# Moving a shared expert from the routing stage into the expert loop of a two-layer kernel

## The chip, the cores and the metric

The kernel runs on one core of one Trainium2 chip. The metric is the device time of one execution, in microseconds. The time before is 2304.41 us, the median of 3 runs (2302.79 to 2309.20).

## The reference, cut to what matters

Two transformer layers with adaptive layer norms over x of shape (2, 1024, 256). The first three parts (attention, a small feed-forward, a second attention) are untouched by the change. The last part is a mixture of experts over the 2048 tokens `xf`:

```python
scores = softmax(xf @ gate_w.T)                       # 64 experts
gate_vals, idx = top_k(scores, 6)
pos = (cumsum(onehot(idx), axis=0) - 1)[...]          # place of a choice within its expert
buf[fe, pos] = token (dropped where pos >= 128)       # 128 slots for each expert
h = silu(xe @ w1) * (xe @ w3);  ye = h @ w2           # xe = the rows in buf
routed = sum over the 6 choices of gate_val * ye[expert, pos]
z = silu(xf @ sw1.T) * (xf @ sw3.T) @ sw2.T           # shared expert, 352 wide (padded to 384)
x = x + gb * (routed + z)
```

## The kernel before

Each engine has its own program (one block per engine); they meet at semaphores, so each engine's queue is in order. Tokens are 16 tiles of 128 (`NT = 16`), u = t % 2 picks one of two buffers. All matmuls on float32 data are two records each in the trace.

**Routing stage, one tile at a time.** VectorE makes the normalised rows `xn` of tile t + 2 (L910) at the head of its work on tile t; before that it waits until GpSimd has made the modulated rows of tile t from the same buffer (`rows`, L1157 to L1159; the semaphore starts at 2). TensorE turns tile t + 1 (L420), ScalarE copies it out with scale and shift (L820), TensorE makes the router's logits (L630) and the shared expert's up products (L636, 12 products of 128 columns, 24 records). VectorE takes the negated maximum (L1102), ScalarE the exponentials (L832), VectorE the reciprocal of the sum (L1104), the probabilities (L1106), the eight largest (L1109), their indices (L1112) and the one-hots of the six choices (L1119, `oh`, 128x6x64 in bf16); it adds the six up to a mask (L1123). Then it does the shared expert's gating (L1130, L1132). For tile t - 1 it then turns counts into positions: TensorE multiplies the mask with a triangle of ones and the sum of all earlier masks with ones (L611, L612), VectorE picks the six positions (L1137, L1139) and makes them one-hot (L1142); then it updates the sum of masks (L1155), and adds the slot table of tile t - 2 (L1149), which TensorE made from one-hot positions and values (L620, 12 records). TensorE's last work of a tile is the shared expert's down product of tile t - 1 (L603, 6 records of 256 columns), which ScalarE copies out (L826).

GpSimd's program for tile t is, in this order: wait until the row store of tile t - 2 has landed, rows times scale (L1357), plus shift (L1360); wait for the one-hots; the values (L1366, 128x768). SyncE stores the rows (L357). SyncE's queue has ahead of the first of these stores the weights of eight experts (L346, L347) and the zero fill of the two sums in memory (L352).

**Expert loop, 64 experts.** TensorE does for expert e: up products (L683), the turn of the gathered rows of expert e + 1 (L673), the down product of expert e - 1 (L690, and L691 with the 48 remaining rows). GpSimd issues the gather of expert e + 4 (L1374) into one of four buffers and the scatter with add of expert e (L1381), which waits for the scatter of expert e - 2 to the same sum. ScalarE does two tanh, the copy of the turned rows and the scaled copy of the output; VectorE four short products. SyncE loads the weights of eight experts ahead. Before expert 0, VectorE multiplies the shared expert's output with its gate and adds it into X (L1192, L1194, two each, 2048 elements). After the loop it does the same with the two sums.

The functions as they stand before:

## Time and profile before

| | |
|---|---|
| median of 3 runs | 2304.41 us |
| the profiled execution | 2302.47 us |
| its span | 2299.7 us |
| busy: TensorE, VectorE, ScalarE, GpSimd | 89%, 49%, 40%, 43% |
| mean granted TensorE clock | 0.962 of 2.4 GHz |
| the routing stage begins (memset L1346) | 1904.80 us |
| first gather (end of the routing stage) | 2047.28 us |
| last scatter issued | 2270.52 us |
| data moved by DMA | 86.74 MB, mean 38 GB/s |

The span goes from the first to the last instruction of the profiled execution; its own time is 2.77 us longer, and it lies 1.94 us under the median of the runs. The last two stages are 395 of 2300 us, so the shares of the whole span tell little of them: they have to be read from stretches of the timeline.

### The profile page before, as it was taken

What the parts mean: (1) busy time and instruction counts of PE and PEld (TensorE: products, weight loads), DVE (VectorE), ACT (ScalarE), POOL (GpSimd) and SP (SyncE); (2) the same over time, 40 slices, a digit from 0 to 9 for tenths busy, and PEclk for the clock granted to TensorE, in tenths of its full rate; (3) what the DMA queues carried; (4) which work ended last, traced back from release to release, by engine and by line L of the source; (5) the groups of instructions that cost most, each with busy time, mean ns of one, the idle gap of its engine ahead of it and who ended that gap; (6) DMA issues with size and microseconds to landing.
All of it is one profiled execution on the core that took longest, in us unless ns stands there. A gap on an engine that the chain in (4) does not pass through costs nothing.

```text
span 2299.7 us, 31452 instructions
## 1 busy us (share of the span) xinstructions
PE 2053.6 (89%) x9648; PEld 1285.3 (56%) x9648; DVE 1129.4 (49%) x2584; ACT 914.6 (40%) x2179; POOL 995.9 (43%) x841
## 2 busy tenths in 40 slices
PE   8799999999999999996689989989999996878884
PEld 5555555555555555554455555555555556866662
DVE  4633433343333334445665655646556565873334
ACT  2143433434343434344544444444444442223331
POOL 1244444454545454502355434444354502447773
PEclk9799999999999999998799999999999998999997
DMA  6000000000000000000000000000000005019996
GB/s 223 10 1 0 22 1 2 0 21 1 2 1 21 1 1 1 28 1 0 0 1 1 1 2 1 1 2 1 1 1 1 14 1 176 18 56 235 245 245 172
DMA packets 47411, 86.74 MB, mean 38 GB/s; under 512 B 7729, under 2 KB 34353, under 8 KB 46641
## 3 DMA queue, kind: packets, MB, share of 16 engines
q1 hardware_dynamic: 34992, 68.26, 8.7%
q0 software_dynamic: 12288, 16.79, 4.5%
q8 instruction: 76, 1.25, 0.2%
q14 instruction: 55, 0.44, 0.1%
HBM read 67.86 MB, written 17.17 MB: 37 GB/s over the span
## 4 chain that ended last, share of the span: by engine, by line
PE 68%; issue 10%; DVE 8%; POOL 5%; DMA 4%; ACT 4%; SPq 1%; DVEq 1%; ACTq 0%; POOLq 0%
PE sco L467 19%; PE ps L508 11%; PE ps L519 10%; PE ps L542 7%; PE ps L452 6%; PE ps L523 6%; DMA routed_sum<-big,toku 3%; PE ps L454 2%; POOL routed_sum L1381 2%; ACT big L743 2%; PE ps L428 2%; POOL big L1374 2%; PE ps L531 1%; DVE Ss L938 1%; PE sco L636 1%
## 5 line engine op out<-in xcount | busy, mean ns | idle before, releaser
L1269 POOL TENSOR_TENSOR rtv<-big,att 128x512 f32<-128x512 f32 (+1 forms) x134 | 170.8, 1274 | 707.1 <-ACT big L749 694.3
L508 PEld LDWEIGHTS ps<-ident,big 128*128 128x128 f32 x2304 | 272.9, 141 | 208.8 <-issue 122.6
L508 PE MATMUL ps<-ident,big 128*128 128x128 f32 x2304 | 333.4, 276 | 33.1 <-ACT big L743 30.1
L743 ACT ACTIVATE big<-rtv,nmax 128x128 f32<-128x128 f32 (+7 forms) x256 | 197.9, 773 | 330.7 <-DVE nmax L938 329.5
L963 DVE COPY PTs<-ps 128x512 f32<-128x512 f32 x216 | 147.7, 684 | 369.3 <-PE ps L508 369.3
L467 PE MATMUL sco<-hT,big 128*128 128x512 f32 (+3 forms) x768 | 304.5, 508 | 16.5 <-issue 16.1
L519 PE MATMUL ps<-PTs,att 128*128 128x512 f32 x576 | 294.7, 593 | 0.0
L938 DVE CUSTOM_DVE_ANT_0 Ss<-sco,rtv 128x128 f32<-128x128 f32 (+7 forms) x256 | 192.3, 751 | 157.1 <-PE sco L467 135.9
L761 ACT ACTIVATE PTs<-ps 128x512 f32<-128x512 f32 x216 | 128.4, 595 | 289.6 <-PE ps L508 289.6
L743 ACT ACTIVATE big<-Ss,nmax 128x128 f32<-128x128 f32 (+7 forms) x256 | 197.2, 770 | 107.9 <-DVE nmax L938 107.9
L938 DVE CUSTOM_DVE_ANT_0 rtv<-sco,rtv 128x128 f32<-128x128 f32 (+7 forms) x256 | 191.7, 749 | 70.9 <-PE sco L467 68.5
L467 PEld LDWEIGHTS sco<-hT,big 128*128 128x128 f32 x768 | 136.7, 195 | 141.8 <-issue 126.1
L467 PE MATMUL sco<-big 128*128 128x512 f32 (+3 forms) x512 | 192.8, 481 | 15.1 <-issue 14.3
L542 PE MATMUL ps<-att,OTs 128*128 128x256 f32 x768 | 188.1, 381 | 11.9 <-DVE OTs L968 11.9
L1275 POOL TENSOR_TENSOR big<-rtv 128x512 f32<-128x512 f32 (+1 forms) x134 | 171.3, 1278 | 10.5
L1273 POOL TENSOR_TENSOR rtv<-big,att 64x512 f32<-64x512 f32 (+1 forms) x134 | 171.0, 1276 | 10.5
L1271 POOL TENSOR_TENSOR rtv<-big,att 64x512 f32<-64x512 f32 (+1 forms) x134 | 170.7, 1274 | 10.5
L467 PEld LDWEIGHTS sco<-big 128*128 128x128 f32 x512 | 97.1, 194 | 120.8 <-issue 115.8
L452 PE MATMUL ps<-hT,att 128*128 128x512 f32 x308 | 147.4, 601 | 9.1 <-ACT Rs L765 7.6
L542 PEld LDWEIGHTS ps<-att,OTs 128*128 128x128 f32 x768 | 135.9, 190 | 34.9 <-issue 21.7
L968 DVE TENSOR_TENSOR OTs<-ps,Rs 128x512 f32<-128x512 f32 (+1 forms) x128 | 71.4, 558 | 145.3 <-PE ps L519 71.7
L749 ACT ACTIVATE big<-ps 128x512 f32<-128x512 f32 x134 | 79.4, 593 | 147.6 <-PE ps L452 125.3
(204 smaller groups left out, 2939.2 us busy)
## 6 DMA issues: line engine op xcount, KB each, us to landing
att<-in_we SPq DMA_DIRECT2D x64, 496.0 KB
routed_sum<-big SPq DMA_DIRECT2D x2, 2176.0 KB, 16.2
vbig<-routed_sum SPq DMA_DIRECT2D x8, 512.0 KB
big<-in_wmod SPq DMA_DIRECT2D x2, 1536.0 KB, 8.5
att<-in_we SPq DMA_DIRECT2D x64, 48.0 KB
att<-in_wq SPq DMA_DIRECT2D x4, 640.0 KB, 4.4
h_rows<-big SPq DMA_DIRECT2D x17, 128.0 KB, 1.7
X<-in_x SPq DMA_DIRECT2D x1, 2048.0 KB, 12.1
```

Of the source, the lines that this page charges most:

```text
L452: last = mm(o, WQ[:, k, m, :], hT[:, k, cols], start=(k == 0), stop=(k == KT - 1))
L467: last = mm(o[:, c0:c1], QT[:, j, i * P:(i + 1) * P], k_rhs, start=True, stop=True)
L508: last_ = tr(ptp[c % 2][:, h * P:(h + 1) * P], Pr[:, i % 2, h, j * P:(j + 1) * P], ident[:])
L519: last_ = mm(OTp[:, :], Vs[:, j, :], PT[0][c % 2], start=(j == 0), stop=(j == i))
L542: last_ = mm(mis[:, 0:M], OTs[:, h * P:(h + 1) * P], WO[:, h, :], start=(h == 0), stop=(h == nh - 1))
L743: af(Pr[:, i % 2, j, 0:(i + 1) * P], Ss[c % 2][:, 0:(i + 1) * P], ACT.Exp, scale=-1.0, bias=nmax[:, c % 2:c % 2 + 1], accum_out=rsum[:, i ...
L938: ve.tensor_tensor_reduce(Ss[c % 2][:, 0:w], sco[c % 2][:, 0:w], causal[:, T - w:T], -1.0, 3.0e38, ALU.add, ALU.min, nmax[:, c % 2:c % 2 + ...
L963: ve.tensor_copy(PT[L][c % len(PT[L])], ptp[1][:, :]).then_inc(s["ptV"], 1)
L1269: gp.tensor_tensor(r[lo:P, 0, :], q[lo:P], rope[lo:P, 0, w], ALU.mult).then_inc(s["ropem"], 1)
L1271: gp.tensor_tensor(r[lo:mid, 1, :], q[mid:P], rope[mid:P, 1, w], ALU.mult).then_inc(s["ropem"], 1)
L1273: gp.tensor_tensor(r[mid:P, 1, :], q[lo:mid], rope[lo:mid, 1, w], ALU.mult).then_inc(s["ropem"], 1)
L1275: gp.tensor_tensor(q[lo:P], r[lo:P, 0, :], r[lo:P, 1, :], ALU.add).then_inc(s["qk"], 1)
```

## The change

The shared expert leaves the routing stage. It is computed in 20 units, one after every third expert's work (experts 2, 5, ... 59): for each block of 512 tokens three "U" units (128 of the 384 inner columns: four products of 512 columns on TensorE, one tanh on ScalarE, two products on VectorE) and two "Z" units (256 tokens each: six products of 256 columns on TensorE, gate and add into X on VectorE). The turned rows go straight to `hT` for all tokens instead of to a buffer of two tiles. All loops of both stages are written out instead of looped.

In the routing stage the mask and its sum go: positions come from the six one-hots themselves (6 + 6 short bf16 products on TensorE in place of 1 + 1), and GpSimd keeps the running sum of one-hots (128x384 bf16) as a new operation at the end of its work on a tile, for tiles 1 to 14. The eight largest are taken from the exponentials, before the reciprocal; the slot tables are summed by TensorE in its accumulator over all tiles, and VectorE copies them once at the end. Nothing changes in SyncE's queue, in GpSimd's gathers and scatters, or in what an expert does.

```diff
+        shared_units = [(k, b, j) for b in range(4) for k, j in (("U", 0), ("U", 1), ("U", 2), ("Z", 0), ("Z", 1))]
+        unit_of = {2 + 3 * n: unit for n, unit in enumerate(shared_units)}
...
+            def positions(t):
+                pe.wait_ge(s_oh, t + 1)
                 pe.wait_ge(s_po, t + 1)
-                mm(posb[:, 0:E], trib[:], mask[:, u, :], start=True, stop=False)
-                mm(posb[:, 0:E], onesb[:], seen[:, u, :], start=False, stop=True).then_inc(s_pos, 1)
+                for k in range(TOPK):
+                    last = mm(posb[:, 0:E], trib[:], oh[:, t % 4, k, :], start=(k == 0), stop=(t == 0 and k == TOPK - 1))
+                if t >= 2:
+                    pe.wait_ge(s_seen, t - 1)
+                if t:
+                    earlier = oh[:, 0] if t == 1 else seen[:, t % 2]
+                    for k in range(TOPK):
+                        last = mm(posb[:, 0:E], onesb[:], earlier[:, k, :], start=False, stop=(k == TOPK - 1))
+                last.then_inc(s_pos, 1)
...
-                pe.wait_ge(s_shf, t + 2)
-                for w in range(2):
-                    for c in range(3):
-                        for k in range(KT):
-                            last = mm(shb[:, w * 512 + c * P:w * 512 + (c + 1) * P], sw13[:, k, w, c * P:(c + 1) * P],
-                                      hTs[:, u, k, :], start=(k == 0), stop=(k == KT - 1))
-                last.then_inc(s_sh, 1)
...
+            for t in range(NT):
+                if t + 1 < NT:
+                    turn_h("D", t + 1, (t + 1) % 2)
+                ffn_tile(t, t % 2, min(t, 2))
+            positions(NT - 1)
             slot_sums(NT - 2, 0)
-            shared_out(NT - 1, 1)
             slot_sums(NT - 1, 1)
...
+            def shared(kind, b, j):
+                block = slice(b * 512, (b + 1) * 512)
+                if kind == "U":
+                    pe.wait_ge(s_shf, 3 * b + j)
+                    pe.wait_ge(s_zf, 2 * b)
+                    for w in range(2):
+                        for k in range(KT):
+                            last = mm(shp[w], sw13[:, k, w, j * P:(j + 1) * P], hT[:, k, block], start=(k == 0), stop=(k == KT - 1))
+                    last.then_inc(s_sh, 1)
+                else:
+                    pe.wait_ge(s_shf, 3 * b + 3)
+                    for a in range(2):
+                        t = 2 * j + a
+                        for c in range(3):
+                            last = mm(shp[j][:, a * M:(a + 1) * M], shT[:, c, t * P:(t + 1) * P], sw2[:, c, :],
+                                      start=(c == 0), stop=(c == 2))
+                    last.then_inc(s_z, 1)
+            pe.wait_ge(s_sws, 16)
+            pe.wait_ge(s_sw2, 16)
+            pe.wait_ge(s_slot, 1)
             turn_rows(0, 0, 1)
-            expert_group(0, first=True)
-            with pe.Fori(1, E // RING - 1) as r:
-                expert_group(r)
-            expert_group(E // RING - 1, last=True)
+            for e in range(E):
+                up(e, e % 2, e % RING, e // RING)
+                if e + 1 < E:
+                    turn_rows(e + 1, e + 1, (e + 1) // 4 + 1)
+                if e:
+                    down(e - 1, (e - 1) % 2, (e - 1) % RING)
+                if e in unit_of:
+                    shared(*unit_of[e])
             down(E - 1, 1, RING - 1)
...
-                act.wait_ge(s_sh, t + 1)
                 for k in range(KT):
-                    last = af(hTs[:, u, k, :], ptp[u][:, k * P:(k + 1) * P], ACT.Identity,
+                    last = af(hT[:, k, t * P:(t + 1) * P], ptp[u][:, k * P:(k + 1) * P], ACT.Identity,
                               bias=modT[:, 1, 6 + k, b:b + 1], scale=modT[:, 1, 8 + k, b:b + 1])
                 last.then_inc(LNS["D"]["hT"], 1)
-            def shared_copy(t):
-                act.wait_ge(s_z, t + 3)
-                af(zall[:, t, :], OTp[:, 0:M], ACT.Copy).then_inc(s_zf, 1)
             turned_copy(0)
...
+            def shared(kind, b, j):
+                if kind == "U":
+                    act.wait_ge(s_sh, 3 * b + j + 1)
+                    act.wait_ge(s_dv, 3 * b + j)
+                    af(shA, shp[0], ACT.Tanh, scale=0.5).then_inc(s_sact, 1)
...
                 v.wait_ge(s_lg, t + 1)
                 ve.tensor_reduce(lmax[:, u:u + 1], mis[:, 0:E], AX.X, ALU.max, negate=True).then_inc(s_lm, 1)
                 v.wait_ge(s_ex, t + 2)
+                ve.max(top8[:, u, :], prob[:, u, :]).then_inc(s_rc, 1)
                 ve.reciprocal(lrec[:, u:u + 1], lsum[:, u:u + 1]).then_inc(s_rc, 1)
                 link(1)
-                ve.tensor_scalar(prob[:, u, :], prob[:, u, :], lrec[:, u:u + 1], None, ALU.mult).then_inc(s_rc, 1)
-                link(2)
-                settle(v, s_passed)
-                ve.max(top8[:, u, :], prob[:, u, :]).then_inc(s_rc, 1)
-                link(3)
-                settle(v, s_passed)
                 ve.max_index(idx8[:, u, :], top8[:, u, :], prob[:, u, :]).then_inc(s_rc, 1)
                 v.wait_ge(s_val, t + 1)
-                ve.tensor_copy(pv[:, u, :, 1], top8[:, u, 0:TOPK])
-                ve.tensor_scalar(pv[:, u, :, 0], tokid[:, bass.ds(t, 1)].to_broadcast([P, TOPK]), 1.0, None, ALU.add).then_inc(s_rc, 1)
-                link(4)
+                link(2)
+                ve.tensor_scalar(pv[:, u, :, 1], top8[:, u, 0:TOPK], lrec[:, u:u + 1], None, ALU.mult)
+                ve.tensor_scalar(pv[:, u, :, 0], tokid[:, t:t + 1].to_broadcast([P, TOPK]), 1.0, None, ALU.add).then_inc(s_rc, 1)
+                link(3)
                 ve.tensor_copy(idxf[:, u, :], idx8[:, u, :]).then_inc(s_rc, 1)
-                link(6)
-                ve.tensor_tensor(oh[:, u], iota[:, 0:E].unsqueeze(1).to_broadcast(choices),
+                link(5)
+                if t >= 4:
+                    v.wait_ge(s_pos, t - 2)
+                    v.wait_ge(s_seen, t - 4)
+                ve.tensor_tensor(oh[:, t % 4], iota[:, 0:E].unsqueeze(1).to_broadcast(choices),
                                  idxf[:, u, 0:TOPK].unsqueeze(2).to_broadcast(choices), ALU.is_equal).then_inc(s_oh, 1)
-                v.wait_ge(s_oh, t + 1)
-                with nc.allow_low_precision("counts up to 16 are exact"):
-                    ve.tensor_reduce(mask[:, u, :], oh[:, u].rearrange("p k e -> p e k"), AX.X, ALU.add).then_inc(s_mk, 1)
-            def shared_hidden(t, u):
-                v.wait_ge(s_sact, t + 1)
-                v.wait_ge(s_shf, t + 1)
-                v.wait_ge(s_z, t + 1)
-                ve.scalar_tensor_tensor(actB[:, u, :], actA[:, u, :], 1.0, shb[:, 0:384], ALU.add, ALU.mult).then_inc(s_dv, 1)
-                v.wait_ge(s_dv, t + 1)
-                ve.scalar_tensor_tensor(actT[:, u, :], actB[:, u, :], 0.5, shb[:, 512:896], ALU.mult, ALU.mult).then_inc(s_shf, 1)
             def place(t, u):
                 v.wait_ge(s_pos, t + 1)
-                ve.tensor_tensor(ohm, oh[:, u], posb[:, 0:E].unsqueeze(1).to_broadcast(choices), ALU.mult).then_inc(s_place, 1)
+                ve.tensor_tensor(ohm, oh[:, t % 4], posb[:, 0:E].unsqueeze(1).to_broadcast(choices), ALU.mult).then_inc(s_place, 1)
                 v.wait_ge(s_place, t * 2 + 1)
                 ve.tensor_reduce(posk[:, u, :], ohm, AX.X, ALU.add).then_inc(s_place, 1)
                 v.wait_ge(s_place, t * 2 + 2)
                 wide = [P, TOPK, CAP]
+                v.wait_ge(s_tbl, t + 1)
                 ve.tensor_tensor(PO[:, u], iota[:].unsqueeze(1).to_broadcast(wide),
                                  posk[:, u, :].unsqueeze(2).to_broadcast(wide), ALU.is_equal).then_inc(s_po, 1)
...
+            for t in range(NT):
+                if t + 2 < NT:
+                    rows(t + 2, t % 2)
+                ffn_tile(t, t % 2, min(t, 2))
             place(NT - 1, 1)
-            sum_slots(NT - 2)
-            sum_slots(NT - 1)
-            v.wait_ge(s_slot, NT + 1)
+            v.wait_ge(s_tbl, NT + 2)
+            ve.tensor_copy(slots.rearrange("p c e -> p (c e)"), sumb[:, 0:2 * E]).then_inc(s_slot, 1)
+            v.wait_ge(s_slot, 1)
             link(ve.tensor_scalar(empty, slots[:, 0, :], 0.0, padid[:, 0:1], ALU.is_equal, ALU.mult))
             ve.scalar_tensor_tensor(toku[:], slots[:, 0, :], -1.0, empty, ALU.add, ALU.add).then_inc(s_tok, 1)
-            v.wait_ge(s_zf, NT + 1)
-            for b in range(B):
-                tiles = slice(b * TT, (b + 1) * TT)
-                link(ve.tensor_tensor(zall[:, tiles, :], zall[:, tiles, :],
-                                      gm[:, 3, b, :].unsqueeze(1).to_broadcast([P, TT, M]), ALU.mult))
-                link(ve.tensor_tensor(X[:, tiles, :], X[:, tiles, :], zall[:, tiles, :], ALU.add))
-            v.sem_inc(s_tok, 1)
...
+            def shared(kind, b, j):
+                if kind == "U":
+                    v.wait_ge(s_sact, 3 * b + j + 1)
+                    v.wait_ge(s_shf, 3 * b + j)
+                    ve.scalar_tensor_tensor(shB, shA, 1.0, shp[0], ALU.add, ALU.mult).then_inc(s_dv, 1)
+                    v.wait_ge(s_dv, 3 * b + j + 1)
+                    v.wait_ge(s_z, 2 * b)
+                    ve.scalar_tensor_tensor(shT[:, j, :], shB, 0.5, shp[1], ALU.mult, ALU.mult).then_inc(s_shf, 1)
+                else:
+                    n = 2 * b + j
+                    t = 4 * b + 2 * j
+                    z = shZ.rearrange("p (a m) -> p a m", a=2)
+                    v.wait_ge(s_z, n + 1)
+                    ve.tensor_tensor(z, shp[j].rearrange("p (a m) -> p a m", a=2),
+                                     gm[:, 3, t // TT, :].unsqueeze(1).to_broadcast([P, 2, M]), ALU.mult).then_inc(s_zf, 1)
+                    v.wait_ge(s_zf, n + 1)
...
+            for t in range(NT):
+                u = t % 2
+                pool.wait_ge(LNS["D"]["xn"], t + 1)
+                pool.wait_ge(s_hst[u], t // 2 * 16 + 16)
+                gp.tensor_tensor(hrow[:, u, :], xn[:, u, :], sm[:, 1, t // TT, :], ALU.mult).then_inc(s_hp, 1)
+                pool.wait_ge(s_hp, t + 1)
+                gp.tensor_tensor(hrow[:, u, :], hrow[:, u, :], sm[:, 0, t // TT, :], ALU.add).then_inc(s_hrow, 1)
+                wide = [P, TOPK, 2, E]
+                pool.wait_ge(s_oh, t + 1)
+                pool.wait_ge(s_tbl, t + 1)
+                gp.tensor_tensor(VAL[:, u], oh[:, t % 4].unsqueeze(2).to_broadcast(wide),
+                                 pv[:, u].unsqueeze(3).to_broadcast(wide), ALU.mult).then_inc(s_val, 1)
+                if 1 <= t < NT - 1:
+                    pool.wait_ge(s_pos, t)
+                    if t >= 2:
+                        pool.wait_ge(s_seen, t - 1)
+                    gp.tensor_tensor(seen[:, 1 - u], oh[:, 0] if t == 1 else seen[:, u], oh[:, t % 4], ALU.add).then_inc(s_seen, 1)
```

## Rows read from the trace of the kernel before

**Rows 1.** Timeline, start of routing: start us, duration us, engine, line, operation, [idle before <- releaser]
```profile
1934.09 0.72 POOL L1357 TENSOR_TENSOR big<-Rs,sm 128x256 f32<-128x256 f32 x1 [11.98 <-DMA h_rows<-big]
1935.07 0.72 POOL L1360 TENSOR_TENSOR big<-big,sm 128x256 f32<-128x256 f32 x1 [0.25 <-POOL big L1357]
1936.12 0.41 DVE L910 TENSOR_SCALAR Rs<-X,t 128x256 f32 x1 [11.62 <-POOL big L1360]
...
1936.45 0.22 DVE L1102 TENSOR_REDUCE big<-ps 128x1 f32<-128x64 f32 x1
```

**Rows 2.** Timeline, end of the routing stage: tile 13, tile 15 and the first gather
```profile
2018.84 0.21 DVE L1102 TENSOR_REDUCE big<-ps 128x1 f32<-128x64 f32 x1
...
2035.28 0.56 DVE L1119 TENSOR_TENSOR big<-iota,big 128x384 bf16<-128x384 f32 x1
...
2047.28 2.96 POOL L1374 DMA_INDIRECT big<-h_rows,toku  x1 [9.75 <-DVE toku L1187]
```

**Rows 3.** Timeline of one steady routing tile, VectorE (DVE) and GpSimd (POOL) alone
```profile
1974.22 0.21 DVE L1102 TENSOR_REDUCE big<-ps 128x1 f32<-128x64 f32 x1
...
1974.90 0.16 DVE L1104 RECIPROCAL big<-big 128x1 f32<-128x1 f32 x1 [0.47 <-ACT big L832]
...
1975.50 0.23 DVE L1109 MAX8 big<-big 128x8 f32<-128x64 f32 x1
...
1976.42 0.56 DVE L1119 TENSOR_TENSOR big<-iota,big 128x384 bf16<-128x384 f32 x1
...
1977.19 1.48 POOL L1366 TENSOR_TENSOR big<-big 128x768 f32<-128x768 bf16 x1 [4.33 <-DVE big L1119]
...
1978.62 0.73 POOL L1357 TENSOR_TENSOR big<-Rs,sm 128x256 f32<-128x256 f32 x1
...
1979.60 0.73 POOL L1360 TENSOR_TENSOR big<-big,sm 128x256 f32<-128x256 f32 x1 [0.25 <-POOL big L1357]
1979.98 1.17 DVE L1142 TENSOR_TENSOR big<-iota,big 128x768 f32<-128x768 f32 x1
```

**Rows 4.** Groups by line, 2100 to 2200 us: busy, mean ns | idle before, releasers
```profile
L1381 POOL DMA_INDIRECT routed_sum<-big,toku x30 | 47.6, 1588 | 12.8 <-issue 9.4 <-DMA routed_sum<-big,toku 3.4
...
L1374 POOL DMA_INDIRECT big<-h_rows,toku x30 | 29.7, 992 | 9.1 <-issue 8.5 <-DMA routed_sum<-big,toku 0.6
```

**Rows 5.** Timeline of the expert loop, TensorE: turns of experts 2, 3 and 63
```profile
2059.01 0.38 PE L673 MATMUL ps<-ident,big 128*128 128x128 f32 x2
...
2061.80 0.38 PE L673 MATMUL ps<-ident,big 128*128 128x128 f32 x2
...
2062.55 0.29 PEld L691 LDWEIGHTS ps<-att,big 48*128 48x128 f32 x2 [0.33 <-issue]
...
2262.97 0.44 PE L673 MATMUL ps<-ident,big 128*128 128x128 f32 x2 [0.16 <-DMA big<-h_rows,toku]
```

**Rows 6.** Stretch of the expert loop: us, busy PE, PEld, DVE, ACT, POOL, clock, DMA
```profile
2060.00:2261.00 201.00, 178.75 (x1082) 129.38 (x1081) 69.27 (x242) 76.19 (x240) 152.09 (x118) 1.00 0.93 231
```

**Rows 7.** Timeline, TensorE: records of 512 columns in layer 0, of 256 in routing
```profile
299.94 1.88 PE L452 MATMUL ps<-hT,att 128*128 128x512 f32 x4
301.66 1.02 PE L467 MATMUL sco<-rtv,big 128*128 128x512 f32 x2
...
1975.81 1.46 PE L603 MATMUL ps<-rtv,big 128*128 128x256 f32 x6
```

**Rows 8.** Groups by line, 1960 to 2030 us: VectorE lines that the change removes
```profile
L1123 DVE TENSOR_REDUCE big<-big 128x64 bf16<-128x384 bf16 x10 | 8.2, 824 | 0.3
...
L1130 DVE SCALAR_TENSOR_TENSOR big<-big,sco 128x384 f32<-128x384 f32 x10 | 5.4, 544 | 0.0
...
L1132 DVE SCALAR_TENSOR_TENSOR big<-big,sco 128x384 f32<-128x384 f32 x9 | 5.0, 554 | 0.3
```

**Rows 9.** Timeline, an early routing tile: VectorE and GpSimd at the same time
```profile
1949.62 1.10 DVE L1142 TENSOR_TENSOR big<-iota,big 128x768 f32<-128x768 f32 x1
1950.16 1.15 POOL L1360 TENSOR_TENSOR big<-big,sm 128x256 f32<-128x256 f32 x1 [0.25 <-POOL big L1357]
```

151 lines of the change are left out of this document (28 added, 123 removed).

## The prediction

> **What bounds the kernel now.** I read the page first: the change touches only the routing stage and the expert loop, the last 395 us of a 2299.7 us span, so everything before stays. Then I read the timeline of the routing stage, tile by tile, and last the expert loop.
>
> *The start of the routing stage* is a transfer. GpSimd can't build the third tile's rows until the first tile's store has landed, behind expert weights and the zero fill in SyncE's queue; it sits idle for 11.98 us, until 1934.09, and VectorE's L1102 of tile 2 comes at 1936.45 [rows 1]. Neither the queue's order nor what is in it changes, so both kernels reach this point at the same time.
>
> *The routing stage from there* runs at one tile in (2018.84 - 1936.45) / 11 = 7.49 us (L1102 of tile 2 to that of tile 13) [rows 1, 2]. VectorE is the bound: in a steady tile [rows 3] it goes from one line to the next with hardly a gap. GpSimd is not: its next row work could be consumed by VectorE earlier than it is.
>
> *The expert loop* is bound by GpSimd's issuing and by the transfers it waits for. A scatter and a gather are 1.59 + 0.99 us and about 0.3 us of issue before each, 3.18 us an expert [rows 4]; TensorE alone would need 2059.01 to 2061.80 = 2.79 us [rows 5]. From the turn of expert 2 to that of expert 63 it took 2262.97 - 2059.01 = 203.96 us for 61 experts, 3.34 each. So TensorE has 203.96 - 61 x 2.79 = 33.8 us to give away, and no more; VectorE and ScalarE are busy 69 and 76 us of 201 [rows 6] and have room for everything that is moved.
>
> **The change in the loop.** The shared expert's products are 12 up units (8 TensorE records of 512 columns each) and 8 down units (12 records of 256 columns). Four records of 128x512 take from 299.94 to 301.66, 0.43 each; six of 256 columns take 1.46 with the last one's drain of 0.38, so 0.216 each [rows 7]. 12 x 8 x 0.43 + 8 x 12 x 0.216 = 41.3 + 20.7 = 62.0 us. The form of the weights changes once more per unit, I put 0.1 us on each, 2 us in all (an estimate, bounds 0 and 0.33 x 20 = 6.6, the idle before the 48-row weights in [rows 5]). Three experts with a unit are 3 x 2.79 + 3.5 = 11.9 us on TensorE against 10.0 of GpSimd and transfers: TensorE becomes the bound, all 33.8 us of its idle time are filled, and the rest is added. **Loop: + 61 x 2.79 + 64 - 204.0 = + 30.2 us.** ScalarE's tanh and VectorE's two or three operations of 512 columns run beside the next expert's up products; TensorE needs their result one unit, three experts, later. The gather of expert k is issued after the scatter of k-5. From the down product of k-5 to the turn of k TensorE went through three experts, 3 x 3.34 = 10.0 us, and what lies beside it (scaled copy, scatter, gather, landing) fitted in; now it is 3 x 2.79 + 3.5 = 11.9 us. That path gets looser. Bounds for the loop: + 26 (transfers and matmuls overlap a little better than the one cycle I read) to + 38 (0.4 us of new waiting per unit).
>
> **The change in the routing stage.** TensorE loses 24 + 6 records a tile and gains ten short bf16 ones; it wasn't the bound. VectorE loses L1123, L1130, L1132 (0.82 + 0.54 + 0.55) [rows 8] and two small adds, and the maximum is taken without waiting for the normalisation, so it starts where L1104 did: 1975.50 - 1974.90 = 0.60 earlier [rows 3]. VectorE's own work per tile falls below 7.49 - 1.91 - 0.60 = 4.98 us. **But that is not the new period.** GpSimd gets a third kind of work, the running sum of one-hots (128x384 bf16), between the values (L1366) and the next tile's rows (L1357, L1360), and its queue is in order. This closes a loop over two engines: one-hots (L1119) -> values -> running sum -> rows of the next tile, two operations -> VectorE's L910, which waits for these rows at the head of its tile, and everything of that tile, behind it -> next one-hots. Its length, step by step:
> L1119 to L1366: 1977.19 - 1976.42 = 0.77; L1366 1.48; the sum, not in the trace: between 0.73 (256 elements) and 1.48 (768) of the same engine, by the line through both 0.92 for 384; L1357 to the end of L1360: 0.98 + 0.73 = 1.71 [rows 3]; end of L1360 to L1102: 1936.45 - 1935.79 = 0.66 [rows 1]; L1102 to L1119: 2.20 less 0.60 = 1.60. Sum 7.14 us (6.95 to 7.7). Before, the same circle was 7.14 - 0.92 + 0.60 = 6.82 and hid behind VectorE's 7.49. So the stage hardly gets faster: the cover of GpSimd's chain is gone. 11 tiles x 0.35 = 3.9 us gained, from 6 down to a loss of 2.
>
> One resource is shared here. GpSimd's 0.73 us add took 1.15 while VectorE's L1142 ran [rows 9], and the new sum stands just where L1142 runs. I take 0.1 us a tile, 1.1 us in all (none is the lower bound, 0.42 x 11 = 4.6 the upper), since in the steady tile of [rows 3] an overlap lengthened only VectorE's side.
> The Trainium skill, SBUF — State Buffer, in the list under its diagram of the ports, says that a VectorE operation with two SBUF inputs and a GpSimd operation that reads SBUF exclude each other for the whole instruction. By that, each of 11 sums would be pushed back by up to L1142's length; it is the second rival below.
>
> **The end of the stage.** From L1102 of tile 13 to the first gather it took 2047.28 - 2018.84 = 28.44 us [rows 2]. The last two tiles have no rows to wait for, so there VectorE's shorter tile does count: two tiles at 4.5 to 5, 9.5 us, and 1.6 to the last one-hots. From these to the gather it was 2047.28 - 2035.28 = 12.0; 1.9 of it (the three lines of [rows 8]) and the last down products ahead of the last slot sums, 1.3 (six records of [rows 7]), go: 8.8. Sum 19.9 us, gain 8.5 (6 to 10; TensorE is less busy and may stand at its lower clock here). At the start of the experts VectorE no longer adds the shared expert into X in four long operations; with them the first gather's issue took 2.96 us against 0.99 later [rows 2, 4]. Gain 2.0 (0 to 3). That work returns in the loop as 8 pairs of short VectorE operations, covered.
>
> **Sum:** + 30.2 - 3.9 + 1.1 - 8.5 - 2.0 = + 16.9 us on the profiled execution's 2302.47. The median of the runs is 2304.41, 1.9 above it, so 2321 us. Under 0.3% (7 us) a measurement of this kernel can't tell from no change.
>
> **Rivals.**
> 1. *Faster: GpSimd doesn't hold the stage.* If the circle over GpSimd isn't closed (its sum much shorter than the rows say, or VectorE's rows work not waiting in fact), the tile falls to VectorE's own 4.9 us: 11 x 2.6 = 28.6 gained there, and the sum is 30.2 - 28.6 - 8.5 - 2.0 = - 8.9, 2296 us. It decides once the circle is under some 5.7 us (11 x 1.8 = 19.8, what is left of the loop's cost after the other gains). Against it: each step of the circle is a row of one execution, and GpSimd's times for one shape are the same wherever nothing collides. Chance 0.10.
> 2. *The two engines exclude each other.* The running sum waits for L1142's 1.1 us in each tile: 11 x 1.1 = 12 us in place of the 1.1 taken, so + 28 and 2332 us. For it: [rows 9]; against it: [rows 3], where L1360 overlaps L1142 and still takes 0.73. Chance 0.15.
> 3. *The units add to the old period and don't fill TensorE's idle time*, since each delays a scatter, and the chain of scatters to one half of the sums goes on at its own 6.7 us for two experts: + 64 instead of + 30, 2355 us. Against it: 11.9 us for three experts leaves that chain 1.9 us. Chance 0.08.
> 4. *No difference.* The gains outside the loop all come out at their long ends, 6 + 10 + 3 = 19 us, and the loop costs 2 us less than its lower bound, + 24: + 5, about 2310 us. Chance 0.17.
> The forecast as worked out: chance 0.50.
>
> **How the numbers follow.** The time is that of the likeliest case, 2321. The range takes in rival 4, the forecast's own bounds (+ 26 - 19 to + 38 - 6 - 0 + 2, so 2311 to 2338) and rival 2: 2304 to 2338. Faster by over 0.3% comes from rival 1 and a little of rival 4's lower end, 0.11; within 0.3%: most of rival 4 and a little of the forecast's lower end, 0.18; slower 0.71.
>
> **What would show it.** In the changed profile: L1102 of tile 2 still near 1936.5; its distance from tile to tile 7.0 to 7.3 us, with VectorE idle over 2 us ahead of L910 on GpSimd's second row operation (rival 1: below 5.5 us, no such idle time); a GpSimd add of 128x384 bf16 of 0.9 us (rival 2: 1.5 to 1.9). In the expert loop TensorE without waits for gathers, three experts and a unit in 11 to 12 us, 512-column records 0.43 apart, the loop some 234 us. It would be wrong if turns of expert rows still wait for gathers in most experts, if the running sum is off the circle, or if instructions of the now unrolled loop arrive late under the full transfer load, which the first, unrolled group of experts doesn't show.

## The result and the profile after

The changed kernel takes 2315.72 us, the median of 8 runs (2311.55 to 2321.21), against 2304.52 (2302.14 to 2309.20, 8 runs): ratio 1.0049, 95% interval 1.0034 to 1.0064. It is slower by 11.2 us; 2321 was predicted, with 2304 to 2338 as range. The profiled execution took 2316.65 us, 14.2 more than the 2302.47 of before.

From the page of the kernel after: span, and busy time by engine.

```profile
span 2314.8 us, 30410 instructions
PE 2065.9 (89%) x9514; PEld 1282.7 (55%) x9514; DVE 1114.4 (48%) x2523; ACT 903.1 (39%) x2159; POOL 1013.4 (44%) x855
```

The busy shares of the whole span moved by at most one point, so they say nothing of 15 us. The stretches do. Kernel after, by stretch: us, busy PE, PEld, DVE, ACT, POOL, granted clock, DMA share, GB/s.

```profile
1950.00:2000.00 50.00, 32.55 (x213) 29.55 (x212) 29.90 (x93) 7.76 (x29) 31.21 (x28) 0.64 0.06 19
2000.00:2050.00 50.00, 32.83 (x212) 28.16 (x212) 28.11 (x79) 8.30 (x30) 26.90 (x24) 0.70 0.12 38
...
2100.00:2150.00 50.00, 50.00 (x274) 34.93 (x273) 20.79 (x62) 17.59 (x58) 32.74 (x26) 1.00 0.83 209
```

In the routing stage (first row; the second also holds its end and the first work on the experts) no engine is busy for two thirds of the time: a circle over several engines sets the pace. In the expert loop (last row) TensorE is busy for 50.00 of 50 us, where it was busy for 178.75 of 201 [rows 6], and the transfers' share fell from 0.93 to 0.83. TensorE alone sets the pace there.

A steady routing tile of the kernel after, timeline, rows of TensorE (PE), VectorE (DVE) and GpSimd (POOL):

```profile
1965.79 0.56 DVE L1097 TENSOR_TENSOR big<-iota,big 128x384 bf16<-128x384 f32 x1
...
1966.43 1.47 POOL L1314 TENSOR_TENSOR big<-big 128x768 f32<-128x768 bf16 x1 [2.56 <-DVE big L1097]
...
1967.44 1.28 DVE L1109 TENSOR_TENSOR big<-iota,big 128x768 f32<-128x768 f32 x1
1967.86 1.62 POOL L1320 TENSOR_TENSOR big<-big 128x384 bf16<-128x384 bf16 x1
...
1969.45 0.72 POOL L1307 TENSOR_TENSOR big<-Rs,sm 128x256 f32<-128x256 f32 x1
1969.48 2.66 PE L620 MATMUL sco<-big 128*128 128x128 f32 x12
1970.25 0.72 POOL L1309 TENSOR_TENSOR big<-big,sm 128x256 f32<-128x256 f32 x1
1971.01 0.41 DVE L891 TENSOR_SCALAR Rs<-X,t 128x256 f32<-128x256 f32 x1 [2.29 <-POOL big L1309]
1971.34 0.22 DVE L1081 TENSOR_REDUCE big<-ps 128x1 f32<-128x64 f32 x1
...
1972.89 0.56 DVE L1097 TENSOR_TENSOR big<-iota,big 128x384 bf16<-128x384 f32 x1
```

Old and new lines answer to each other like this: one-hots L1119 and L1097, values L1366 and L1314, row operations L1357, L1360 and L1307, L1309, rows on VectorE L910 and L891, maximum L1102 and L1081, place step L1142 and L1109; the running sum is L1320. One can walk the circle: one-hots, values, sum, two row operations, rows on VectorE, maximum, one-hots again at 1972.89, 7.10 us later. VectorE stands idle for 2.29 us ahead of L891, and what released it is GpSimd's second row operation. Both were named as signs of the forecast. But the sum, L1320, takes 1.62 us, the sign of the second rival. It runs beside VectorE's L1109, which itself takes 1.28.

Ends of the stretches of the kernel after, timeline:

```profile
1935.87 0.22 DVE L1081 TENSOR_REDUCE big<-ps 128x1 f32<-128x64 f32 x1
...
2013.91 0.22 DVE L1081 TENSOR_REDUCE big<-ps 128x1 f32<-128x64 f32 x1
...
2024.39 0.90 POOL L1320 TENSOR_TENSOR big<-big 128x384 bf16<-128x384 bf16 x1
...
2025.36 1.03 DVE L1097 TENSOR_TENSOR big<-iota,big 128x384 bf16<-128x384 f32 x1
...
2027.47 1.75 DVE L1109 TENSOR_TENSOR big<-iota,big 128x768 f32<-128x768 f32 x1
...
2029.71 4.55 PE L620 MATMUL sco<-big 128*128 128x128 f32 x24
...
2035.43 1.17 POOL L1327 DMA_INDIRECT big<-h_rows,toku  x1 [7.03 <-DVE toku L1133]
...
2045.05 0.38 PE L654 MATMUL ps<-ident,big 128*128 128x128 f32 x2
...
2277.58 0.38 PE L654 MATMUL ps<-ident,big 128*128 128x128 f32 x2
```

The last two are the turns of experts 2 and 63. The expert loop of the kernel after, the chain that ended last (start, us, what): the first two U units, and two Z units in a row.

```profile
2049.29 3.63 PE sco L682 x8
...
2061.11 3.63 PE sco L682 x8
...
2084.76 2.79 PE sco L689 x12
...
2095.74 2.79 PE sco L689 x12
```

Three experts and a U unit take 2061.11 - 2049.29 = 11.82 us, three and a Z unit 2095.74 - 2084.76 = 10.98. Less 3 x 2.79 that is 3.45 and 2.61 a unit, 12 x 3.45 + 8 x 2.61 = 62.3 us for the 20. The loop is 61 x 2.79 + 62.3 = 232.5 us, and 2277.58 - 2045.05 = 232.53 was measured: there isn't 0.1 us of waiting in it.

**Where the time went**, in us, from the profiled executions:

| stretch | before | after | difference | predicted |
|---|---|---|---|---|
| start to tile 2's maximum | 1936.45 | 1935.87 | -0.6 | 0 |
| 11 routing tiles | 82.39 | 78.04 | -4.4 | -2.8 |
| tile 13's maximum to first gather | 28.44 | 21.52 | -6.9 | -8.5 |
| first gather to turn of expert 2 | 11.73 | 9.62 | -2.1 | -2.0 |
| turn of expert 2 to that of 63 | 203.96 | 232.53 | +28.6 | +30.2 |
| to the end | 36.73 | 37.22 | +0.5 | 0 |
| span | 2299.7 | 2314.8 | +15.1 | +16.9 |

The unchanged work ahead of tile 2 took 1928.98 to 1942.05 us in the thirteen profiled executions of this study, so single spans can't be compared to better than that. I compare from tile 2's maximum to the end instead: 363.25 before and 378.93 after, +15.7; and, where a time is claimed, the ratio of many runs.

### The profile page after: what moved, and what is told of

It reads as the page before. It is cut to its first block, busy times and chain, and to the rows that moved or that the text cites. A ratio compares the mean times of both kernels' runs of the same rounds, so it can differ in the third digit from the quotient of the medians.

```text
span 2314.8 us, 30410 instructions
## 1 busy us (share of the span) xinstructions
PE 2065.9 (89%) x9514; PEld 1282.7 (55%) x9514; DVE 1114.4 (48%) x2523; ACT 903.1 (39%) x2159; POOL 1013.4 (44%) x855
## 4 chain that ended last, share of the span: by engine, by line
PE 78%; DVE 7%; issue 7%; ACT 4%; DMA 2%; POOL 2%; SPq 1%; DVEq 0%; ACTq 0%; POOLq 0%
PE sco L469 19%; PE ps L510 11%; PE ps L521 10%; PE ps L544 7%; PE ps L454 6%; PE ps L525 6%; PE sco L664 4%; PE ps L456 2%; ACT big L738 2%; PE ps L430 2%; PE sco L682 2%; PE ps L672 2%; PE ps L671 1%; PE ps L533 1%; PE sco L689 1%
## 5 line engine op out<-in xcount | busy, mean ns | idle before, releaser
L469 PE MATMUL sco<-hT,big 128*128 128x512 f32 (+3 forms) x768 | 305.4, 510 | 17.2 <-issue 16.9
```

The source lines that it names most:

```text
L469: last = mm(o[:, c0:c1], QT[:, j, i * P:(i + 1) * P], k_rhs, start=True, stop=True)
```

## The experiments

Each kernel below lists the same stretches. "Tile" is the mean of the 11 tiles, "end" goes from tile 13's maximum to the first gather, "loop" from the turn of expert 2 to that of expert 63, "total" from tile 2's maximum to the end of the span; the ratio is to the kernel before, each in its own batch of runs.

| kernel | tile | end | loop | total | ratio (95%) |
|---|---|---|---|---|---|
| before | 7.49 | 28.44 | 203.96 | 363.25 | 1 |
| after | 7.09 | 21.52 | 232.53 | 378.93 | 1.0049 (1.0034 to 1.0064) |
| e4, no shared expert | 7.09 | 22.71 | 205.11 | 352.65 | 0.9940 (0.992 to 0.996) |
| b1, before without it | 7.17 | 25.30 | 206.02 | 356.07 | 0.9970 (0.995 to 0.9989) |
| e5, half of it | 7.10 | 23.09 | 217.01 | 365.08 | 0.9995 (0.9977 to 1.0013) |
| e9, half, 8 gather buffers | 7.10 | 21.50 | 201.44 | 349.22 | 0.9941 (0.9918 to 0.9963) |
| b3, before with 8 buffers | 7.48 | 28.42 | 194.36 | 357.24 | 0.9996 (0.9981 to 1.0011) |
| e1, sum on VectorE | 6.23 | 21.82 | 232.53 | 369.2 | 1.0021 (1.0002 to 1.0039) |
| e6, iota in PSUM | 6.38 | 19.78 | 232.53 | 369.28 | 1.0008 (0.9994 to 1.0022) |
| e2, rows first | 5.74 | 21.63 | 232.53 | 363.76 | 1.0005 (0.999 to 1.002) |
| b2, b1 with iota in PSUM | 6.72 | 25.82 | 209.54 | 356.3 | 0.9941 (0.9921 to 0.9961) |
| e7, e2 and e6 | 4.83 | 19.45 | 233.24 | 351.92 | 0.9928 (0.9902 to 0.9954) |
| e11, e7 with 8 buffers | 4.74 | 19.34 | 232.52 | 350.3 | 0.9937 (0.9917 to 0.9956) |

The totals are of one profiled execution each, the ratios of four to ten runs. Both put the kernels in nearly the same order, but not always by the same amount: against the kernel after, e1's total is 9.7 us shorter and its ratio says 6.4, e2's 15.2 and 10.1. The tile and the loop are the firmer numbers; for whole kernels the ratio decides.

### What sets the routing tile

**e1: the running sum moved to VectorE**, behind the place step of tile t - 1. If GpSimd's chain is the circle, the tile loses the sum.

```diff
+                if 1 <= t < NT - 1:
+                    v.wait_ge(s_oh, t + 1)
+                    if t >= 2:
+                        v.wait_ge(s_seen, t - 1)
+                    ve.tensor_tensor(seen[:, 1 - u], oh[:, 0] if t == 1 else seen[:, u], oh[:, t % 4], ALU.add).then_inc(s_seen, 1)
...
-                if 1 <= t < NT - 1:
-                    pool.wait_ge(s_pos, t)
-                    if t >= 2:
-                        pool.wait_ge(s_seen, t - 1)
-                    gp.tensor_tensor(seen[:, 1 - u], oh[:, 0] if t == 1 else seen[:, u], oh[:, t % 4], ALU.add).then_inc(s_seen, 1)
```

> The changed kernel with the running sum of one-hots on VectorE, behind its place step, instead of on GpSimd. My theory (the routing tile of 7.09 us is a circle over GpSimd's values, running sum, two row operations and VectorE's one-hots): the circle loses the sum's 1.62 us, the tile takes 5.4 to 5.6 us, 11 tiles give 17 us, with the end of the stage some 19 us: about 2297 us, ratio to the kernel before 0.996 to 0.998. Rival (VectorE or TensorE at its lower clock holds the stage): the tile stays at 6.8 to 7.1 us and the time at 2313 to 2317 us.

The tile fell to 6.23 us. The direction is that of the circle: VectorE got 0.88 us more work and the tile still got 0.86 shorter. The size isn't the one expected (5.4 to 5.6 us, ratio 0.996 to 0.998). Timeline of a steady tile of e1:

```profile
1963.24 1.28 DVE L1109 TENSOR_TENSOR big<-iota,big 128x768 f32<-128x768 f32 x1
1963.67 1.44 POOL L1312 TENSOR_TENSOR big<-Rs,sm 128x256 f32<-128x256 f32 x1
1964.45 0.88 DVE L1124 TENSOR_TENSOR big<-big 128x384 bf16<-128x384 bf16 x1
...
1965.19 0.72 POOL L1314 TENSOR_TENSOR big<-big,sm 128x256 f32<-128x256 f32 x1
...
1965.94 0.41 DVE L891 TENSOR_SCALAR Rs<-X,t 128x256 f32<-128x256 f32 x1 [0.62 <-POOL big L1314]
```

The first row operation now stands where the sum stood, beside the place step, and takes 1.44 us; the same operation took 0.72 in the kernel after. So 1.62 us left the circle and 0.72 came back. Both operations of GpSimd that started beside L1109 took 0.7 us more than alone: that points to a collision of two engines, and not to a property of the sum. e6 tests it.

**e6: the constant that VectorE compares with (`iota`) is read from PSUM**, so that L1109 and L1097 have one input in SBUF instead of two.

```diff
+            iotap = OTp[:, 0:CAP]
+            link(ve.tensor_copy(iotap, iota[:]))
...
-                ve.tensor_tensor(oh[:, t % 4], iota[:, 0:E].unsqueeze(1).to_broadcast(choices),
+                ve.tensor_tensor(oh[:, t % 4], iotap[:, 0:E].unsqueeze(1).to_broadcast(choices),
...
-                ve.tensor_tensor(PO[:, u], iota[:].unsqueeze(1).to_broadcast(wide),
+                ve.tensor_tensor(PO[:, u], iotap.unsqueeze(1).to_broadcast(wide),
```

> The changed kernel with the row of numbers 0 to 127, which VectorE compares in its one-hots and its place step, copied once into a free PSUM bank, so that these operations have one SBUF input and not two. Theory (the running sum takes 1.62 us and not 0.90 because VectorE's place step with two SBUF inputs runs beside it): the sum takes 0.90 us, the tile 7.09 - 0.72 = 6.37 us, 11 tiles give 8 us: about 2307 us. Rival (the running sum is slow for another reason, such as its two bf16 inputs): 1.62 us and 7.09 us stay, 2315 us.

The tile fell to 6.38 us. Timeline of e6:

```profile
1961.45 0.96 DVE L1111 TENSOR_TENSOR big<-ps,big 128x768 f32<-128x768 f32 x1
1961.87 0.91 POOL L1322 TENSOR_TENSOR big<-big 128x384 bf16<-128x384 bf16 x1
```

The same two operations at the same distance, and now they take 0.96 and 0.91 us instead of 1.28 and 1.62. No work was removed. 7.10 - 6.38 = 0.72 us a tile is the collision, and the sum alone lost 1.62 - 0.91 = 0.71. (In the kernel after the sum of tile 14, with L1109 already over, took 0.90 at 2024.39.) The place step isn't quicker for reading PSUM as such. In the kernel after, with both inputs in SBUF and GpSimd idle, it takes 0.96 us too:

```profile
2031.09 0.96 DVE L1109 TENSOR_TENSOR big<-iota,big 128x768 f32<-128x768 f32 x1
```

In the kernel after the three instructions run one behind the other, though their rows overlap: the values end at 1967.90, the place step 0.82 us later at 1968.72, the sum another 0.76 later at 1969.48. Each ends behind the last by its whole own time less 0.14 us. The Trainium skill, SBUF — State Buffer, in the list under its diagram of the ports, says that a VectorE operation with two inputs in SBUF and a GpSimd operation that reads SBUF exclude each other; the two traces agree.

**e2: order instead of speed.** GpSimd makes the rows of tile t + 1 ahead of the values and the sum of tile t. Nothing becomes shorter, but VectorE no longer waits for rows behind its own one-hots: the circle is cut.

```diff
-            for t in range(NT):
+            def made_rows(t):
...
+            made_rows(0)
+            for t in range(NT):
+                u = t % 2
+                if t + 1 < NT:
+                    made_rows(t + 1)
```

> The changed kernel with GpSimd's order turned: the rows of tile t + 1 ahead of the values and the running sum of tile t; same operations. My theory: this opens the circle altogether, since the rows no longer wait for the one-hots of the tile before; what is left is the larger of VectorE's own work (4.8 us) and GpSimd's own (values 1.5, sum 0.9 to 1.6, rows 1.5: 3.9 to 4.7), so a tile of 4.8 to 5.2 us, 11 tiles give 21 to 25 us: about 2293 us, ratio 0.993 to 0.997. Rival (the operations of the two engines exclude each other, so that their sum counts, not their order): 6.5 us or more a tile and over 2308 us.

The tile fell to 5.74 us, not as far as the 4.8 to 5.2 expected; nor did the ratio, 1.0005. A stretch and a piece of the timeline of e2:

```profile
1960.00:2000.00 40.00, 25.20 (x208) 23.79 (x207) 35.98 (x95) 8.06 (x29) 32.07 (x29) 0.80 0.07 24
```

```profile
1967.74 1.87 DVE L1109 TENSOR_TENSOR big<-iota,big 128x768 f32<-128x768 f32 x1
1968.76 1.62 POOL L1325 TENSOR_TENSOR big<-big 128x384 bf16<-128x384 bf16 x1
1969.54 0.99 DVE L891 TENSOR_SCALAR Rs<-X,t 128x256 f32<-128x256 f32 x1
```

VectorE is busy for 35.98 of 40 us and is the bound again, but part of this is time in which it only waits for GpSimd: L1109 takes 1.87 and L891 0.99 us, 0.96 and 0.41 alone.

**e7: both edits together.** If e2 is held up by the collision alone, the two give more than their sum.

> Both together: GpSimd's rows of tile t + 1 ahead of values and sum of tile t, and the numbers 0 to 127 in PSUM. With the rows first alone the tile took 5.74 us, VectorE 90% busy, its place step 1.3 to 1.9 us and its L891 0.99 us beside GpSimd. Theory (these two are lengthened by GpSimd's use of SBUF): the place step goes to about 1.0 us, the tile to 4.9 to 5.2 us, 22 us less than the changed kernel, 2294 us, ratio to the kernel before 0.995 to 0.998. Rival (VectorE's operations are as long for their own sake): 5.7 us a tile and 2302 us as with the rows first alone.

The tile is 4.83 us, a little under the 4.9 to 5.2 expected, and the kernel takes 2287.15 us, ratio 0.9928 (0.9902 to 0.9954), also better than the 0.995 to 0.998 expected. It is faster than the kernel before and the kernel after, and it is the first rival made real: VectorE's own work, under 4.98 us by the prediction, as the period. Timeline of e7:

```profile
1966.35 0.96 DVE L1111 TENSOR_TENSOR big<-ps,big 128x768 f32<-128x768 f32 x1
1966.78 0.91 POOL L1327 TENSOR_TENSOR big<-big 128x384 bf16<-128x384 bf16 x1
1967.22 0.61 DVE L891 TENSOR_SCALAR Rs<-X,t 128x256 f32<-128x256 f32 x1
```

Of the 27.0 us between the totals of e7 and after, 11 x (7.09 - 4.83) = 24.9 lie in the tiles and 2.1 at the end of the stage.

### What the units cost in the loop

**e4: no units.** The shared expert is left out of the kernel after.

```diff
-        unit_of = {2 + 3 * n: unit for n, unit in enumerate(shared_units)}
+        unit_of = {2 + 3 * n: unit for n, unit in enumerate(shared_units[:0])}
```

> The changed kernel without the 20 units: the shared expert is left out. My theory (the units first fill TensorE's idle time, the rest is added): the loop from the turn of expert 2 to that of expert 63 goes back from 232.5 to about 204 us, held by GpSimd's issuing and the transfers, 28 us less, 2287 us, TensorE waiting for gathers again. Rival (the units add in full): 64 us less, 2252 us.

The loop takes 205.11 us, within 1.2 of the 203.96 of before: writing it out changed next to nothing, and the units cost 232.53 - 205.11 = 27.4 us. Loops without units took from 204.0 to 209.5 us in single executions (before, b1, b2), so this is good to a few us; the ratios, 1.0049 and 0.9940, say 25. The third rival wanted 62. Turns of expert rows wait for gathers again; e4's waits (engine line waited for: us, times, longest):

```profile
PE ps L654 <- DMA big<-h_rows,toku: 20.4, 37, 1.9
```

In the kernel after that line is missing in the same stretch, 2060 to 2250 us. GpSimd waits there instead, for the scaled copy of an expert that TensorE, held up by a unit, gives out later. Waits of the kernel after:

```profile
POOL routed_sum L1334 <- ACT big L844: 29.7, 13, 2.6
```

**e5: half the units**, one after every sixth expert; the shared expert of tokens 1024 to 2047 is left out. If TensorE's idle time can be filled freely, ten units (31 us) should fit into it nearly unseen.

```diff
-        unit_of = {2 + 3 * n: unit for n, unit in enumerate(shared_units)}
+        unit_of = {2 + 6 * n: unit for n, unit in enumerate(shared_units[:10])}
```

> The changed kernel with the 10 units of the first two blocks only, one after every sixth expert from 2 to 56; the shared expert of tokens 1024 to 2047 is left out. My theory: 10 units are 32 us of TensorE, and it has 33.8 us idle, so the loop takes 204 to 210 us, at most 6 us more than without units, and the whole about 2290 us. Rival (cost in proportion): half of the 28.6 us, a loop of 218 us and 2301 us.

The loop takes 217.01 us. **My theory missed here**: half of the work costs 217.01 - 205.11 = 11.9 us, nearly half of 27.4. e5's waits in the same stretch:

```profile
POOL routed_sum L1334 <- ACT big L844: 13.0, 6, 2.9
...
PE ps L654 <- DMA big<-h_rows,toku: 10.0, 22, 0.9
POOL routed_sum L1334 <- DMA routed_sum<-big,toku: 9.9, 7, 2.3
```

Both engines wait, each for the other. Behind a unit the scaled copy comes late and GpSimd's scatter with it; a few experts later GpSimd and the transfers are behind, and TensorE waits for gathers. With gathers only four experts ahead TensorE can't save up the time that a unit will take.

**e9: e5 with eight gather buffers**, gathers eight experts ahead. The shared expert of tokens 1024 to 2047 is left out here too.

```diff
-        xe = big[:, 7680:8704].rearrange("p (u n) -> p u n", u=4)
+        xe = vbig[:, 0:8, 0:M]
...
-                if e + 4 < E:
+                if e + 8 < E:
...
-                    gather(e + 4)
+                    gather(e + 8)
```

> The changed kernel with the 10 units of the first two blocks (the shared expert of tokens 1024 to 2047 is left out), as in the run with half the units, but with eight buffers of gathered rows in place of four, the gather eight experts ahead. There the loop took 217.0 us where 205.1 was the time without units and 202 the work of TensorE. Theory (TensorE never gets ahead of GpSimd, so that a unit delays the next scatter by what it takes, and the time is lost to the slower engine): with deeper gathers TensorE gets ahead by two or three experts and the unit is hidden, the loop takes 205 to 209 us, the whole about 2291 us. Rival (the scatters' own chain, two to one sum at a time, is what is delayed): 215 to 218 us as before.

The loop takes 201.44 us: 15.6 less than e5, less than the 205 to 209 expected, and even less than e4, which has no unit but four buffers only. The nearest loop without units and with eight buffers is that of b3 below, in the kernel before: 194.36. Against it the ten units still cost some 7 us. TensorE's work is 61 x 2.79 + 31.1 = 201.3 us, and it is busy throughout. One stretch each of e5 and e9, columns as above:

```profile
2080.00:2230.00 150.00, 142.44 (x819) 102.12 (x818) 57.79 (x182) 53.93 (x172) 107.94 (x84) 1.00 0.90 229
```

```profile
2080.00:2230.00 150.00, 150.00 (x897) 110.84 (x896) 62.36 (x199) 56.00 (x188) 112.25 (x88) 1.00 0.95 248
```

**b3: the kernel before with eight gather buffers**, the same edit. It tells whether the depth was what kept the old loop above its floor.

> The kernel before, complete, with eight buffers of gathered rows in place of four. Theory (its loop is held by GpSimd's issuing, 3.18 us an expert, and loses 0.16 more because nothing runs ahead): the loop goes from 204.0 to 194 to 200 us, 2297 to 2301 us. Rival (the transfers themselves are the bound at 93% busy): 203 to 205 us.

The loop takes 194.36 us, 9.6 less. That is as long as GpSimd's issuing alone, 61 x 3.18 = 194.0 [rows 4]. But the total fell by only 6.0 (the tail after expert 63 grew from 36.73 to 40.75 us), and the runs show 0.9996 (0.9981 to 1.0011), nothing measurable. In its stretch from 2060 to 2250 us ScalarE waits for scatters:

```profile
ACT big L866 <- DMA routed_sum<-big,toku: 106.7, 50, 3.6
```

So the waiting goes from the gathers to the scatters, and my reading of the longer tail is that their backlog has to drain after the loop. Why 6.0 us less in the profiled execution don't show in the medians stays open.

**e11: e7 with eight gather buffers.** The theory says that buffers give nothing where TensorE is never idle.

> The fastest version so far (rows first, numbers in PSUM, all 20 units) with eight buffers of gathered rows. Theory (with 20 units TensorE is the bound of the loop, so buffers for gathers give nothing): the loop stays at 232 to 233 us, tile at 4.8 us, the time at 2285 to 2289 us, ratio to the kernel before 0.991 to 0.995. Rival (the units still lose time to waits that the trace puts on TensorE's busy time): the loop below 228 us.

The loop takes 232.52 us, the same as with four; ratio 0.9937 (0.9917 to 0.9956), the same as e7.

### What the shared expert cost at its old place

**b1: the kernel before without the shared expert**: its products, tanh, gating, copies and the four long operations ahead of expert 0 are left out. With e4 this splits the change in two: the move, and the new way of routing.

```diff
-                for w in range(2):
-                    for c in range(3):
-                        for k in range(KT):
-                            last = mm(shb[:, w * 512 + c * P:w * 512 + (c + 1) * P], sw13[:, k, w, c * P:(c + 1) * P],
-                                      hTs[:, u, k, :], start=(k == 0), stop=(k == KT - 1))
-                last.then_inc(s_sh, 1)
...
-                if behind >= 1:
-                    shared_out(t - 1, 1 - u)
...
-                shared_hidden(t, u)
...
-                if t:
-                    shared_copy(t - 1)
```

> The kernel before without the shared expert (its products, tanh, gating, the copies out and the four long operations that add it into X are left out). Theory: the old routing tile is left with VectorE's other work, 7.49 - 1.10 = 6.4 us, and a circle over GpSimd of about the same length; 11 tiles give 12 us, the end of the stage about 3, the start of the experts 2, the loop stays at 204 us: 17 us less, 2285 to 2288 us. So in its old place the shared expert costs some 17 us, against 28 in the loop. Rival (its products on TensorE held the old stage): the tile below 6 us and 2280 us or less.

The total is 356.07 us, so at its old place the shared expert cost 363.25 - 356.07 = 7.2 us, not the 17 expected. At its new place it costs 378.93 - 352.65 = 26.3. **The move costs 19.1 us; the new routing, compared without a shared expert on either side, gives back 356.07 - 352.65 = 3.4.** 19.1 - 3.4 = 15.7 is the whole difference. These are single executions. The ratios (b1 0.9970, e4 0.9940, after 1.0049), times 2304 us, say 7, 25, 18 and 7 us in place of 7.2, 26.3, 19.1 and 3.4, each good to 5 to 7 us: the cost of the move is sure, the size of what the routing gives back is not. The tile is why it was so cheap: it falls only to 7.17 us where 6.4 was expected. Timeline of b1:

```profile
1965.32 1.25 DVE L1114 TENSOR_TENSOR big<-iota,big 128x768 f32<-128x768 f32 x1
1965.93 1.22 POOL L1324 TENSOR_TENSOR big<-big,sm 128x256 f32<-128x256 f32 x1 [0.18 <-POOL big L1321]
1966.49 0.71 DVE L1127 TENSOR_TENSOR big<-big 128x64 bf16<-128x64 bf16 x1
```

With VectorE's work shorter, its place step slides onto GpSimd's second row operation, which then takes 1.22 us instead of 0.73, and VectorE's sum of masks (L1127) ends as that row operation does, after 0.71 us instead of the 0.18 of the kernel before. VectorE still holds the tile and never waits for GpSimd at a semaphore there; most of the time that it was freed of comes back as longer instructions. The same collision sits behind VectorE's time in either kernel.

**b2: b1 with iota in PSUM** (the shared expert left out as in b1), to test that reading.

> The kernel before without the shared expert, as in the run b1, but with the numbers 0 to 127 in a PSUM bank. In b1 the tile fell from 7.49 to 7.17 us only, not to 6.4: the place step took 1.25 us beside GpSimd's row operation (1.14 to 1.22 us, 0.72 alone), and the small sum of masks behind it 0.71 us where it had taken 0.18. Theory (these three are what the two engines cost each other through SBUF inputs, and took back what the shared expert's leaving gave): place step 0.96, sum of masks 0.2, row operation 0.72 us, the tile 6.3 to 6.5 us, some 8 us under b1 from tile 2 on. Rival (they grew because they wait for results of another engine): the tile stays at 7.1 us or more.

Place step and row operation fell to 0.96 and 0.73 us. The tile fell to 6.72 only, where 6.3 to 6.5 was expected; the sum of masks, whose two inputs stay in SBUF, still takes 0.59 us and ends 0.04 us after the row operation. Timeline of b2:

```profile
1988.58 0.96 DVE L1116 TENSOR_TENSOR big<-ps,big 128x768 f32<-128x768 f32 x1
1989.28 0.73 POOL L1326 TENSOR_TENSOR big<-big,sm 128x256 f32<-128x256 f32 x1 [0.25 <-POOL big L1323]
1989.46 0.59 DVE L1129 TENSOR_TENSOR big<-big 128x64 bf16<-128x64 bf16 x1
```

The place step's 1.25 - 0.96 = 0.29 and the sum of masks' 0.71 - 0.59 = 0.12 are 0.41 of the 0.45 us a tile. The total of this one execution didn't fall with it, 356.3 against 356.07: 11 x 0.45 = 5.0 us came off the tiles, and the loop took 3.5 more (209.54 against 206.02), the end of the stage 0.5. The ratios did, from 0.9970 to 0.9941, though their intervals just overlap. The old loop, in which TensorE and GpSimd wait for each other, took 204.0 to 209.5 us in executions of programs that don't differ in it; the loop with all units took 232.5 in five executions of six and 233.2 in the sixth. What is firm of b2 is its tile.

## Why the prediction was right, and where it wasn't

**The loop: right.** +30.2 was predicted, +28.6 measured. Its sum was 61 x 2.79 + 64, and only the last term was too big: the 62.0 us of products came out as 62.3 with their transitions, so the 2 us for changing the form of the weights aren't there. Three experts and a unit took 11.82 and 10.98 us, where 11 to 12 was said. e4 excludes the third rival.

**The reason given for it: right in this case, wrong as a rule.** "All 33.8 us of its idle time are filled" holds when there is enough work that TensorE never waits again. e5 shows that half of the work doesn't go into the same idle time. Two engines that alternate through short buffers take longer than the busier of them: 217.0 us for 201.3 (e5), 204.0 for 194.0 (before). With eight buffers both come down to the busier engine's own time (e9: 201.4; b3: 194.4). My check of the path from scatter to gather (11.9 us against 10.0) compared periods, and not how far ahead one engine can run.

**The circle over GpSimd: right in its mechanism and its length, by two errors that cancel.** 7.14 + 0.1 was predicted, 7.09 measured. By the prediction's steps, from the tile above:

| step | predicted | measured |
|---|---|---|
| one-hots to values | 0.77 | 0.64 |
| values | 1.48 | 1.43 |
| running sum, with what contention adds | 0.92 + 0.10 | 1.59 |
| two row operations, start to end | 1.71 | 1.52 |
| end of them to maximum | 0.66 | 0.37 |
| maximum to one-hots | 1.60 | 1.55 |
| sum | 7.24 | 7.10 |

**The step that failed is "I take 0.1 us a tile" for the sum's contention.** Alone it takes 0.90 us, as the line through two sizes gave (0.92). Beside L1109 it takes 1.62. The row that decided against the second rival was [rows 3], in which L1360 overlaps L1142 and takes 0.73. It can't decide that: there GpSimd came first and VectorE's instruction paid, 1.17 us for the 0.96 it takes alone. In [rows 9] VectorE came first and GpSimd paid. Which of them pays is a matter of order, and in the new order GpSimd comes second, on the circle. The rival's mechanism was real with a chance of 0.15 given; its price was 0.72 us a tile, 7.9 us in 11, and not 12, as the sum waits only for what is left of L1109.

The other error is in the links: 0.13, 0.19 and 0.29 us shorter than read from the looped program. GpSimd's two row operations start 0.80 us apart instead of 0.98 (in every second tile of the kernel before it was 0.90), and VectorE starts 0.04 us after the second one instead of 0.33. The loops are written out after the change. For VectorE the trace of the kernel before bears this out, as its tiles 0 and 1 are written out ahead of the loop. Timeline of its tile 0:

```profile
1909.21 0.72 POOL L1360 TENSOR_TENSOR big<-big,sm 128x256 f32<-128x256 f32 x1 [0.26 <-POOL big L1357]
1909.97 0.41 DVE L910 TENSOR_SCALAR Rs<-X,t 128x256 f32<-128x256 f32 x1 [1.87 <-POOL big L1360]
```

The row operation ends at 1909.93, and VectorE starts 0.04 us later; in tile 2, inside the loop, it was 0.33 [rows 1]. For GpSimd it stays open: the change also took out the semaphore increment (`settle`) ahead of each of its operations, and no run parts the two.

**The end of the stage: a gain of 6.9 us instead of 8.5.** Two tiles and the way to the last one-hots took 2025.36 - 2013.91 = 11.45 us for 11.1. From there to the gather it was 10.07 for 8.8: the place step stands beside GpSimd's values and takes 1.75 us, and the last slot sums take 4.55 us for 24 records, at a mean granted clock of 0.62 (2029.71 to 2034.26 us). e6, without the collisions, has 19.78 us for the predicted 19.9, and its last slot sums still take 4.20; so the collisions are what the sum lacked here.

**The first gathers: -2.1 for -2.0. The start: no change, as argued.** The total, +16.9, was measured as +15.1 in spans and +11.2 in medians. Three terms missed by 1.6 us each, the loop and the tiles to the better and the end of the stage to the worse. That two of them cancel, like the two errors inside the tile, is luck. The 4 us between spans and medians lie within what single executions differ by.

**The fourth rival, no difference, needed the loop at +24 and 19 us of gains.** The loop didn't go under +28, and 13.4 us of gains were there. With the collision and the circle removed (e7), the gains are more than the loop costs.

## What to carry to other kernels

Cost work at both places before moving it: the shared expert cost 7.2 us beside the routing, where collisions with GpSimd took back most of what VectorE would have saved without it, and 26.3 in a loop where 62 us of products met 33.8 us of idle TensorE. Where an instruction is put on VectorE or GpSimd, look at what the other one does at that moment, and in which order they start: reading a constant from PSUM took 0.7 us off a tile, a change of order in one queue 1.4, both together 2.3. Idle time of an engine that alternates with another is not free room: see first how many buffers lie between them (the same half of the work cost 11.9 us with four; with eight it cost some 7, and the loop as a whole got 15.6 us shorter).
